# Collecting the first six blocks of a sorted mixture of experts with wide products

## What was changed

SOON goes from 4 to 6. VectorE makes eight comparisons, one for each sequence and for all six blocks at once (128x768), each in a buffer of its own. TensorE multiplies each sequence's token rows by them with a product of 512 columns and one of 256, summed over the sequences in two PSUM banks; ScalarE copies the two results to a new buffer from which the gate and up products of blocks 0 to 5 read. All of it stands ahead of the first gate product. The filling products behind the counting are 13 and stand ahead of the reading of the block addresses, where 6 stood behind it. The first scattered rows are read for blocks 6 and 7.

```diff
--- before.py
+++ after.py
@@ -37,7 +37,7 @@
 EPS = 1e-5
 VAR_DOWN = 2.0 ** -64
 NB = 2 * T // P + E - 1
-SOON = 4
+SOON = 6
 ROUND = 1.5 * 2.0 ** 23
 QMAX = 32767.0
 NEG = -1e15
@@ -79,7 +79,7 @@
 ROW = P + 1
 SLOT_ROWS = 16 * (NB * P // 16 + 1)
 LOADS = (SOON, SOON + 2, SOON + 6, SOON + 12, NB)
-FILL_SCATTER, FILL_TABLE = 6, 28
+FILL_COUNT, FILL_TABLE = 13, 28
 LAYERS = 12
 FOLDED = (0, 1, 4, 5, 6, 7, 9, 10)
 SUMMED = (2, 3, 8, 11)
@@ -359,6 +359,9 @@
         s_gap = A(6140, B)
         s_rel = A(6148, SOON, B)
         s_soon = A(26000, SOON, P)
+        s_xe = A(26768, SOON * P)
+        s_places = [v[:, 0:SOON * P].rearrange("p (j s) -> p j s", j=SOON)
+                    for v in (A(6528, T), A(8576, T), A(512, 768), A(1408, T), A(3456, 768), sq, rstd, hsum)]
         s_diag = (A(6528, B, P), A(8576, B, P))
 
 
@@ -467,8 +470,8 @@
         LEFT = {"a_kproj": 2, "a_qproj": 2, "a_q_ready": 2, "a_k_ready": 2, "a_kb0": GH, "a_kb1": GH, "a_vproj": 1, "a_v_ready": 1,
                 "a_scores": WAVES, "a_mx": WAVES, "a_z": WAVES, "a_p": WAVES, "a_turned": WAVES, 
                 "a_pt": WAVES, "a_weighed": B, "a_rec": B, "a_oT": B, "a_rope_k": 0, "a_rope_q": 0,
-                "m_logits": 1, "m_lg": 1, "m_e": 1, "m_pad": (1, SOON + 1), "m_parts": (3, 4), "m_wturned": 1, "m_wT": 1, "m_spread": (2 * E, NB), "m_xw": (2 * E, NB),
-                "m_xwh": (2 * E, NB), "m_xwl": (2 * E, NB),
+                "m_logits": 1, "m_lg": 1, "m_e": 1, "m_pad": (1, B + 1), "m_parts": (3, 4), "m_wturned": 1, "m_wT": 1, "m_spread": (2 * E, 2 + NB - SOON), "m_xw": (2 * E, NB),
+                "m_xwh": (2 * E, NB), "m_xwl": (2 * E, 2 + NB - SOON),
                 "m_xh": 2, "m_xl": 2, "m_wh": (2 * E, 2), "m_split": (E, 1),
                 "m_gate": UNITS, "m_silu": UNITS, "m_up": UNITS, "m_hid": UNITS, "m_hh": UNITS, "m_hl": UNITS, "m_down": (UNITS[0] - 2, 0),
                 "m_load0": (16 * E, 64), "m_load1": (16 * E, 16), **{f"m_c{slot}": (0, 16) for slot in range(SLOTS)}}
@@ -995,6 +998,13 @@
         def y_of(j):
             return s_soon[:, j, :] if j < SOON else s_xs[:, j, 0:P]
 
+        def x_of(j):
+            return s_xe[:, j * P:(j + 1) * P] if j < SOON else s_xT[:, j % 2, :]
+
+        def taken(j):
+
+            return 1 + j // 4 if j < SOON else 3 + j - SOON
+
         def sorted_gpsimd(pool):
             pool.wait_ge(S("f2_attn"), 2)
             nc.gpsimd.iota(s_dest[:, :, :, P], [[T, 2], [P, B]], channel_multiplier=1).then_inc(R("m2", "_split"), 1)
@@ -1028,20 +1038,21 @@
             for k in range(1, B + 1):
                 ins = mm(ps[:, 3, k * E:(B + 1) * E], upto[:, 1, :], s_mask[:, 0:(B + 1 - k) * E], start=False, stop=(k == B), skip_group_check=True)
             ins.then_inc(R("m2", "_wturned"), 1)
+            fill(FILL_COUNT, 6)
             waits(pe, "m2")("_wT", 1)
             octals = [pe.value_load(s_off[0:1, n:n + 1], min_val=0, max_val=2 ** 24 - 1) for n in range(3)]
             at = [octals[j // 8] // 8 ** (j % 8) % 8 * M2_COLS for j in range(NB)]
-            fill(FILL_SCATTER, 6)
+            waits(pe, "m2")("_parts", 4)
+            for b in range(B):
+                waits(pe, "m2")("_pad", b + 1)
+                for lo, hi in ((0, 4), (4, SOON)):
+                    ins = mm(ps[:, 4 + lo // 4, 0:(hi - lo) * P], s_rows[:, 0, b, 0:P], s_places[b][:, lo:hi, :], start=(b == 0), stop=(b == B - 1),
+                             skip_group_check=True)
+                    if b == B - 1:
+                        ins.then_inc(R("m2", "_xwl"), 1)
             waits(pe, "m2")("_load0", 16 * E // 2)
 
             def turn_x(j):
-                if j < SOON:
-                    waits(pe, "m2")("_parts", 4)
-                    waits(pe, "m2")("_pad", j + 1)
-                    for b in range(B):
-                        ins = mm(ps[:, 4, 0:P], s_rows[:, 0, b, 0:P], s_diag[j % 2][:, b, :], start=(b == 0), stop=(b == B - 1))
-                    ins.then_inc(R("m2", "_xwl"), 1)
-                    return
                 if j in LOADS:
                     waits(pe, "m2")(f"_c{LOADS.index(j)}", 16)
                 nc.tensor.transpose(ps[:, 4, 0:P], s_xs[:, j, 0:P], ident).then_inc(R("m2", "_xwl"), 1)
@@ -1050,7 +1061,7 @@
                 for k, (name, freed) in enumerate((("_gate", "_silu"), ("_up", "_hid"))):
                     if j >= 2:
                         waits(pe, "m2")(freed, j - 1)
-                    mm(ps[:, 2 * k + j % 2, 0:M2_HID], s_xT[:, j % 2, :], s_wflat[:, bass.ds(at[j] + k * M2_HID, M2_HID)],
+                    mm(ps[:, 2 * k + j % 2, 0:M2_HID], x_of(j), s_wflat[:, bass.ds(at[j] + k * M2_HID, M2_HID)],
                        start=True, stop=True).then_inc(R("m2", name), 1)
 
             def turn_h(j):
@@ -1070,19 +1081,20 @@
                              s_wflat[0:M2_ROWS, bass.ds(at[j] + 2 * M2_HID + c * P, P)], start=(c == 0), stop=(c == M2_CH - 1))
                 ins.then_inc(R("m2", "_xw"), 1)
 
-            turn_x(0)
             for j in range(NB + 2):
                 if j < NB:
-                    waits(pe, "m2")("_spread", j + 1)
-                    if j + 1 < NB:
+                    waits(pe, "m2")("_spread", taken(j))
+                    if SOON <= j + 1 < NB:
                         turn_x(j + 1)
                     gate_up(j)
+                if j == 1:
+                    waits(pe, "m2")("_spread", 2)
                 if 1 <= j <= NB:
                     turn_h(j - 1)
                 if j >= 2:
                     down(j - 2)
             fill(FILL_TABLE, 6)
-            waits(pe, "m2")("_pad", SOON + 1)
+            waits(pe, "m2")("_pad", B + 1)
             for p in range(2):
                 waits(pe, "slots")(("_z", "_p")[p], 32)
                 for b in range(HB * p, HB * (p + 1)):
@@ -1102,8 +1114,8 @@
             nc.scalar.preload_act_table(ACT.Silu)
 
             def take_x(j):
-                waits(act, "m2")("_xwl", j + 1)
-                if j >= 2:
+                waits(act, "m2")("_xwl", taken(j))
+                if j >= SOON + 2:
                     waits(act, "m2")("_up", j - 1)
                 nc.scalar.activation(s_xT[:, j % 2, :], ps[:, 4, 0:P], ACT.Copy).then_inc(R("m2", "_spread"), 1)
 
@@ -1117,9 +1129,11 @@
                 waits(act, "m2")("_xw", j + 1)
                 nc.scalar.activation(y_of(j), ps[:, 7, 0:P], ACT.Copy).then_inc(R("m2", "_xwh"), 1)
 
-            take_x(0)
+            for lo, hi in ((0, 4), (4, SOON)):
+                waits(act, "m2")("_xwl", taken(lo))
+                nc.scalar.activation(s_xe[:, lo * P:hi * P], ps[:, 4 + lo // 4, 0:(hi - lo) * P], ACT.Copy).then_inc(R("m2", "_spread"), 1)
             for j in range(NB + 2):
-                if j + 1 < NB:
+                if SOON <= j + 1 < NB:
                     take_x(j + 1)
                 if j < NB:
                     silu(j)
@@ -1181,14 +1195,9 @@
             link(V.tensor_tensor(s_rel, s_rel, s_mx.unsqueeze(1).to_broadcast(wide), ALU.add))
             link(V.tensor_tensor(s_rel, s_rel, blocks, ALU.subtract))
 
-            def places(j):
-                if j >= 2:
-                    waits(dve, "m2")("_xwl", j - 1)
-                V.tensor_tensor(s_diag[j % 2], s_rel[:, j].unsqueeze(2).to_broadcast([P, B, P]),
-                                W("m2_slot").unsqueeze(1).to_broadcast([P, B, P]), ALU.is_equal).then_inc(R("m2", "_pad"), 1)
-
-            for j in range(2):
-                places(j)
+            for b in range(B):
+                V.tensor_tensor(s_places[b], s_rel[:, :, b].unsqueeze(2).to_broadcast([P, SOON, P]),
+                                W("m2_slot").unsqueeze(1).to_broadcast([P, SOON, P]), ALU.is_equal).then_inc(R("m2", "_pad"), 1)
             link(V.tensor_tensor(s_t, s_v, s_mx.unsqueeze(2).to_broadcast([P, B, E]), ALU.is_equal))
             link(V.tensor_tensor(s_v, chosen, s_t, ALU.subtract))
             for k, taken in ((1, s_t), (0, s_v)):
@@ -1208,15 +1217,13 @@
                 V.tensor_copy(s_hT[0:M2_ROWS, j % 2, :], ps[0:M2_ROWS, 5 + j % 2, :]).then_inc(R("m2", "_hl"), 1)
 
             def diagonals():
-                waits(dve, "m2")("_xwl", SOON)
+                waits(dve, "m2")("_xwl", 2)
                 for k in range(2):
                     for b in range(B):
                         ins = V.tensor_scalar(s_diag[k][:, b, :], ident, s_wk[:, k, b:b + 1], None, ALU.mult)
                 ins.then_inc(R("m2", "_pad"), 1)
 
             for j in range(NB + 1):
-                if j + 2 < SOON:
-                    places(j + 2)
                 if j < NB:
                     hidden(j)
                 if j >= 1:
```

## The computation

```python
h = _rmsnorm(x, ln2_w)
logits = h @ router_w
probs = jax.nn.softmax(logits, axis=-1)
topv, topi = jax.lax.top_k(probs, TOPK)          # TOPK = 2 of E = 8
topv = topv / jnp.sum(topv, axis=-1, keepdims=True)
weights = jnp.sum(jax.nn.one_hot(topi, E, dtype=h.dtype) * topv[..., None], axis=-2)
gate = jnp.einsum('bsd,edm->bsem', h, w_gate)    # d = 128, m = 448
up = jnp.einsum('bsd,edm->bsem', h, w_up)
act = jax.nn.silu(gate) * up * weights[..., None]
moe = jnp.einsum('bsem,emd->bsd', act, w_down)
return x + moe
```

## Baseline

| what | value |
|---|---|
| median time | 988.45 us |
| the profiled execution | 990.82 us, span 989.0 us |
| TensorE busy, mean granted clock | 92%, 0.98 |
| block addresses written by VectorE (L1173) | 591.73 to 591.89 us |
| TensorE's next work, filling products, starts | 594.09 us |
| last of 16 scatters issued, 0.96 us long | 612.34 us |
| read of the first scattered rows: issue, transpose of block 4 that waited for it | 614.63, 617.08 us |
| granted clock 588.5 to 594, 594 to 597, 597 to 602 us | 0.72, 0.50, 0.93 |
| granted clock 612 to 617, 617 to 623, 623 to 677 us | 1.00, 0.72, 1.00 |

### One profiled run, no edit

How to read it: one execution, slowest core, us unless ns; L and a number is a source line. 1 busy time by engine, 2 the same in 40 slices (tenths; PEclk the granted TensorE clock), 3 DMA queues, 4 the chain that set the end, 5 groups by cost and what they waited for, 6 DMA issues and landing times.

```text
span 989.0 us, 15417 instructions
## 1 busy us (share of the span) xinstructions
PE 908.0 (92%) x5251; PEld 572.4 (58%) x5271; DVE 672.0 (68%) x1114; ACT 557.2 (56%) x969; POOL 181.8 (18%) x155
## 2 busy tenths in 40 slices
PE   9989998999899878989899967999899999999997
PEld 5566645665545533436545635776246777777775
DVE  4566627777779568568658853532547988888896
ACT  5356624556545444466456531332476888888886
POOL 0111022332000000000020006332301333334430
PEclk9999999999999998999999999999999999999999
DMA  9000000101000000000000052302107978888872
GB/s 352 1 1 0 0 8 25 45 19 62 1 2 1 2 0 1 0 1 2 1 1 2 2 236 65 103 23 62 43 1 178 231 224 222 223 227 227 227 213 71
DMA packets 27747, 76.77 MB, mean 78 GB/s; under 512 B 4464, under 2 KB 10864, under 8 KB 27264
## 3 DMA queue, kind: packets, MB, share of 16 engines
q1 hardware_dynamic: 26448, 73.50, 25.7%
q0 software_dynamic: 1248, 2.57, 0.8%
HBM read 72.31 MB, written 5.27 MB: 78 GB/s over the span
## 4 chain that ended last, share of the span: by engine, by line
PE 67%; DVE 16%; ACT 9%; issue 6%; DMA 2%; SPq 0%; POOL 0%; DVEq 0%; another core or an unknown queue 0%; ACTq 0%; POOLq 0%
PE ps L698 10%; PE ps L700 9%; PE ps L699 9%; PE ps L547 4%; PE ps L539 3%; PE ps L1053 3%; PE ps L564 2%; PE ps L558 2%; PE ps L1069 2%; PE ps L211 2%; ACT arena L1705 2%; PE ps L1353 2%; ACT rstd L229 2%; ACT rstd L232 1%; DVE arena L671 1%
## 5 line engine op out<-in xcount | busy, mean ns | idle before, releaser
L698 PE MATMUL ps<-parts 128*128 128x512 f32 x416 | 177.8, 427 | 7.1 <-DVE parts L912 3.4
L700 PE MATMUL ps<-parts 128*128 128x512 f32 x416 | 163.4, 393 | 0.0
L699 PE MATMUL ps<-parts 128*128 128x512 f32 x416 | 163.2, 392 | 0.0
L728 ACT ACTIVATE parts<-ps 128x512 fp32r<-128x512 f32 x192 | 114.9, 598 | 62.7 <-PE ps L700 33.6
L732 DVE TENSOR_TENSOR parts<-ps,parts 128x512 fp32r<-128x512 f32 x192 | 131.1, 683 | 1.0 <-ACT parts L728 0.9
L2252 DVE TENSOR_TENSOR ps<-ps,arena 128x512 f32<-128x512 f32 x156 | 109.2, 700 | 24.6 <-DVE parts L732 13.5
L698 PEld LDWEIGHTS ps<-parts 128*128 128x128 f32 x416 | 77.9, 187 | 63.4 <-DVE ps L2252 31.2
L1851 ACT ACTIVATE ps<-ps 128x512 f32<-128x512 f32 x156 | 90.8, 582 | 13.6 <-PE ps L700 2.8
L716 POOL TENSOR_TENSOR parts<-ring,zeros 128x1024 fp32r<-128x1024 f32 (+2 forms) x36 | 50.9, 1422 | 241.8 <-PE ps L700 189.4
L700 PEld LDWEIGHTS ps<-parts 128*128 128x128 f32 x416 | 78.1, 188 | 17.9
L252 PE MATMUL ps<-zeros 128*128 128x512 bf16 x289 | 74.8, 411 | 10.2 <-issue 6.1
(11 more groups left out here) (422 smaller groups left out, 1417.9 us busy)
## 6 DMA issues: line engine op xcount, KB each, us to landing
arena<-m_comb SPq DMA_DIRECT2D x156, 256.0 KB, 4.1
ring<-m_in SPq DMA_DIRECT2D x20, 512.0 KB, 5.5
arena<-m_in SPq DMA_DIRECT2D x4, 1408.0 KB
pack<-pack_in SPq DMA_DIRECT2D x1, 2058.5 KB, 10.6
ring<-m_up_in SPq DMA_DIRECT2D x8, 256.0 KB, 2.6
slots_x<-empty_in SPq DMA_DIRECT2D x1, 1491.6 KB, 6.7
pack<-pack_in SPq DMA_DIRECT2D x1, 1185.0 KB, 14.8
pack<-pack_in SPq DMA_DIRECT2D x1, 1149.5 KB, 12.5
```

What stands on the lines that cost most here:

```text
L698: nc.tensor.matmul(dst, w_high, x_high, start=start, stop=False, skip_group_check=True)
L699: nc.tensor.matmul(dst, w_high, x_low, start=False, stop=False, skip_group_check=True)
L700: return nc.tensor.matmul(dst, w_low, x_high, start=False, stop=stop, skip_group_check=True)
L728: nc.scalar.activation(m_hh[0:rows, p], ps[0:rows, src, :], ACT.Copy).then_inc(R(t, "_hh"), 1)
```

## Timing with the edit

New time over old: 0.9928, so faster.

The changed kernel took 979.64 us (median of five, 978.4 to 985.07) against 988.45 us (median of five, 987.16 to 991.66): a ratio of 0.9928 with a 95% interval of 0.9906 to 0.9951. At that ratio the gain is 0.0072 x 988.45 = 7.1 us. It was measured once more beside the other kernels of this study: 980.09 us against 990.62 us, ratio 0.9919 (0.9884 to 0.9955). The changed kernel's profiled execution, at 985.07 us, is the longest of its five.

The account below looks back on a forecast made before the run. TensorE bounds the flowing blocks; two more done during the scatter save 5.9 us, plus some of 1.9 us lost after the wait. With late scatters or ScalarE's standstill, half the gain seemed likely: 985.6 us, range 981.8 to 988.9.

Parts of the forecast that it names:

- What bounds the stage: Second mixture's 23 sorted blocks: TensorE bounds them at 2.94 us each; directly collected blocks only fill time until 617.1 us.
- The cost of the collection: Wide products on TensorE: 1.29 us per sequence, eight times 10.3 us, from 594.1 us to near 604.4.
- The clock: First block after the wait for scattered rows: without idle time, some of its 1.9 us loss (4.84 against 2.94) returns.
- Two things eat from this ... Half of the gain seems likely.: Late scattered rows or a ScalarE standstill in the second mixture; either leaves 1.4 us, plus what the clock gives.
- the scatters, held up by the comparisons: GpSimd's scatters: eight comparisons run 7.4 us on end and may hold them some 4.5 us; rows land at 621.6.
- a standstill of ScalarE: ScalarE stood still until 609.44, 4.5 us after its input, hidden under the wait; the new order leaves little to hide it.
- The way to the slower side: Scatters held 4.5 us, then holds of 4.5 and 3 us without slack: 990.5 us; slower 0.11.

## Looking back

### Why the prediction was right about the gain and wrong about what would eat it

The prediction gave 985.6 us, with a range of 981.8 to 988.9; the changed kernel took 979.64 us.

The main cause of the measured gain: the wide products put two more blocks of 2.95 us each through TensorE while the scattered rows are on their way, and TensorE no longer stands idle before those rows, so it doesn't lose 1.8 us to a low clock behind the wait. The stage from the counting of the tokens to the last down product fell from 93.36 to 85.96 us: 5.9 us for the two blocks, 1.8 us for the clock, less 0.3 us by which the first scattered block comes later. Measured as a whole the kernel took 0.9928 (0.9906 to 0.9951) of its time, about 7.1 us less, with medians of 979.64 and 988.45 us.

**What bounds the stage: right.** The prediction said that the blocks collected directly are worth having only as work for the time of the scatter. With the wide products for four blocks alone the stage took 91.98 us, TensorE stood idle for 6.51 us ahead of the first scattered block, and the whole kernel's ratio to the one before, 0.9975 (0.9942 to 1.0007), can't be told from 1.

**The cost of the collection: right.** Eight times 1.29 us, 10.3 us, was foretold from the rate of the gate and up pair; it took 10.16 us to the start of the first copy (593.39 to 603.55) and 10.55 us to the end of the last product. The changed kernel's trace came to this stage 0.87 us earlier than the one before; with that put back, the first copy started at 604.4 us and the last product ended at 604.8 us (604.4 foretold), and TensorE came to the first scattered block at 617.4 us (616.7 foretold). Both halves of the change are needed for the whole gain: with six blocks collected in the old manner TensorE came to the first scattered block 3.9 us later and the stage took 89.82 us, 983.94 us in all.

**The clock: right in kind, and left half open in the sum.** The prediction counted on "some of the 1.9 us" that the first scattered block lost behind the wait; it was 1.80 us. With filling products put at the wait of the kernel before, the step behind the wait fell from 4.86 to 3.14 us at a granted clock of 1.00, which shows that the idle time is the cause. The two levels, 0.50 and 1.00 in the profile, are 1.2 and 2.4 GHz. The Trainium skill, page "TensorE: Matmul & The Clock Gate", section "Part 1: The HAM clock gate", says that a gate passes half or all of the clock's pulses depending on how busy the engine has been. By that page an idle stretch ahead of heavy products is paid for in the products; the trace agrees, with 0.50 behind 5.81 us of idle time when the filling was taken out (the stage then took 2.67 us longer) and 1.00 behind 2.99 us with it. The prediction let the collection start at 594.1 us at the full rate and never said that this rests on the 13 filling products; without them 2.67 us of the gain are gone.

**The step that failed: "Two things eat from this ... Half of the gain seems likely."** The two were the scatters, held up by the comparisons, and a standstill of ScalarE. Neither ate anything to speak of, and because of them the range began at 981.8 us, above the plain sum of the gain (988.45 - 5.9 - 1.8 = 980.8) and above the measured median.

The scatters were foretold to be held for some 4.5 us by comparisons that run 7.4 us on end. They were held for 1.98 us in four holds (1.52, 1.43, 1.44 and 1.43 us instead of 0.96), where the kernel before had lost 1.63 us in two, so the rows' read was issued only 0.35 us later. The misreading was this: in the kernel before, a scatter had begun at 594.30 us while two comparisons ran from 593.09 to 595.45 us, and ended 0.84 us behind them. The prediction took it as held by the whole run of comparisons. But it had begun just as the second comparison did, and waited for that one alone:

```profile
594.23 1.22 DVE L1187 TENSOR_TENSOR arena<-arena,pack 128x1024 f32<-128x1024 f32 x1
```

In the changed kernel eight comparisons follow each other, each 0.95 us long and 0.87 us behind the one before. The scatter begun at 596.98 us met the comparison of 596.63 us, which ended at 597.58 us; it ended at 598.42 us, again 0.84 us behind, while the next comparison was running. All 21 lengthened scatters of the seven traces end 0.83 to 0.84 us behind the end of one comparison, whether another comparison follows or not. So a row of comparisons doesn't keep GpSimd out; a scatter waits for one of them at most.

The Trainium skill, page "SBUF — State Buffer", section "SBUF: two separate sides", says that a VectorE instruction with two SBUF inputs and a GpSimd instruction that reads SBUF exclude each other, and that whichever starts first has the port pair that they share for its whole instruction. The trace agrees in that the hold ends with the running comparison (about 0.5 us a hold in the changed kernel). It does not agree for the other direction: the comparisons kept their 0.87 us while scatters ran beside them. The same page, section "Who interferes with whom", tells of a probe in which VectorE's tensor_tensor did not hold up a DMA; here it did, and the measurement decides. That it is this port was not tested by itself.

How much is lost depends on where in a comparison the scatters begin, which the prediction had no means to know: it was 1.98 us in all three traces with eight comparisons of 768 elements, 3.7 us with six blocks collected one by one, and nothing with eight comparisons of 512 elements. With TensorE only 0.2 us behind the rows' landing, 3.7 us in place of 1.98 would have cost some 1.5 us (an estimate, 3.7 - 1.98 - 0.2). So the scatters were the right thing to watch, with too high a price.

The second was the standstill of ScalarE in the kernel before, 4.5 us until 609.44 us with its input long there, and one of 3.5 us until 615.30 us behind it. The profile named no releaser for it, and the prediction treated it as a cost of the kernel. It did not come back in the trace of the changed kernel or in the five traces of the experiments, two of which have the old collection and the same copies. One execution can't tell a habit of a kernel from an accident. What caused it stays open.

**The way to the slower side** (both holds in a row on a path without slack, 990.5 us) had the right condition, since TensorE now comes to the rows 0.2 us after they land, and no slack is left; but nothing used it up. Its sum doesn't come out of its own terms: with rows at 621.6 us, and TensorE 7.5 us late at 624.2, the later of the two is 7.1 us behind 617.1, which gives 988.45 + 7.1 - 5.9 = 989.7 us, and all 12 us in a row would give 994.6.

### What to carry to other kernels

Count work that fills a wait by how much of the following work it brings forward, and stop where it reaches the moment at which the wait would end. More than six blocks was not tried. Here two more blocks were worth their full 2.95 us each because the collection had been made short enough (10.2 us for six blocks) for all of it to fit. Idle time of TensorE was paid twice here, once as such and once as slower products behind it (1.72 us behind the wait of the kernel before; 2.67 us in the changed kernel's collection when the filling ahead of it was left out), so products that compute nothing can be worth their place ahead of a stretch that sets the end. A standstill that names no releaser should be found in a second trace before it goes into a sum, and a hold between two engines should be measured to the end of the one instruction that it waits for, not to the end of the group in which the profile lists that instruction.

### What the runs showed of the hardware

A comparison lengthens a scatter that begins while it runs by what is left of the comparison, less 0.13 us (a scatter takes 0.96 us, and a held one ends 0.83 us behind the comparison). So the phase decides, and the length of a comparison only through it. At 768 elements (0.87 us apart) four scatters of 16 were lengthened by 0.47 to 0.56 us each, the same four in all three traces; they began 0.60 to 0.69 us ahead of the end of a comparison. At 512 elements not one was, though four began while comparisons ran: the comparisons are 0.63 us apart and the scatters 1.26 us, so that each of the four began within 0.09 us of the end of a comparison. One of them, with the comparison that was about to end (and the next one, of 591.32 us, did not hold it either):

```profile
590.71 0.68 DVE L1197 TENSOR_TENSOR sq<-arena,pack 128x512 f32<-128x512 f32 x1
...
591.33 0.96 POOL L1017 DMA_INDIRECT slots_x<-arena  x1 [0.30 <-issue]
```

The longest holds, 2.31 and 2.15 us with six blocks collected one by one, were scatters that began 0.27 and 0.11 us ahead of a comparison and still waited for all of it, while others that began 0.05 to 0.13 us ahead of one were not lengthened. Why those differ stays open.

Executions differ by several us in stretches that the change doesn't touch. In the kernel before, two memsets of GpSimd that frame such a stretch began at 238.21 and 409.64 us, 171.4 us apart; with four wide blocks, whose code up to there is the same, it was 238.08 and 404.17, 166.1 us. The granted clock from 380 to 400 us was 0.83 in the one and 1.00 in the other. That is 5.3 us, against 7.4 us in the stage that the change rebuilds. Two traces of the changed kernel, with the same code throughout, have 169.7 and 171.4 us there.
